# Masked attention in nine groups of key tiles instead of eight, with three buffers of exponentials instead of two

## The edit

The 26 key tiles are cut into nine groups, eight of three and one of two, instead of eight with a group of four at either end. `prob` and `prob_hl` get three buffers instead of two, each of three tiles. TensorE scores group g+2 in turn g instead of g+1, so a group is weighed three groups behind the latest scored one; the two score buffers stay, and as nine is odd they alternate by step as well. The max blocks are spread over nine turns, GpSimd's low half is that of group 4 instead of 3, the masks' pieces come a group later on ScalarE, and the reciprocal of a step's sums moves into turn 2 of the next step.

```diff
--- before.py
+++ after.py
@@ -60,19 +60,21 @@
 LOADS = ((0, 5), (5, 10), (10, CHUNKS))
 
 
-GROUPS = [4, 3, 3, 3, 3, 3, 3, 4]
+GROUPS = [3, 3, 3, 3, 3, 3, 3, 3, 2]
 FIRST = [sum(GROUPS[:g]) for g in range(len(GROUPS))]
 NG = len(GROUPS)
-assert sum(GROUPS) == TILES and NG % 2 == 0
+GCOLS = max(GROUPS) * C
+PROBS = 3
+assert sum(GROUPS) == TILES and NG % 2 == 1 and NG % PROBS == 0
 MAXCOLS = 512
 MAXBLOCKS = -(-N // MAXCOLS)
 PIECE = 2 * N // H
 
 
-WITH_GROUP = {6: (2, range(0, 1)), 7: (2, range(1, 3)), 8: (2, range(3, 5)), 1: (1, range(5, 7)),
-              2: (1, range(7, 9)), 3: (1, range(9, 11)), 4: (1, range(11, 13)), 5: (1, range(13, 14))}
+WITH_GROUP = {6: (2, range(0, 1)), 7: (2, range(1, 3)), 8: (2, range(3, 5)), 9: (2, range(5, 6)), 1: (1, range(6, 8)),
+              2: (1, range(8, 10)), 3: (1, range(10, 12)), 4: (1, range(12, 13)), 5: (1, range(13, 14))}
 assert 2 * MAXBLOCKS == 14
-POOL_GROUPS = (3,)
+POOL_GROUPS = (4,)
 DVE_GROUPS = tuple(g for g in range(NG) if g not in POOL_GROUPS)
 RING = 2 * MAXBLOCKS + 2
 assert RING % 2 == 0
@@ -363,8 +365,8 @@
                  spare[:, :].bitcast(BF16).rearrange("p (a n) -> p a n", a=2)]
         Q = sb("Q", [P, 2, H, C], F16)
         Q2 = sb("Q2", [P, 2, C], F16)
-        prob = sb("prob", [P, 2, 4 * C], F32)
-        prob_hl = sb("prob_hl", [P, 2, 2, 4 * C], F16)
+        prob = sb("prob", [P, PROBS, GCOLS], F32)
+        prob_hl = sb("prob_hl", [P, PROBS, 2, GCOLS], F16)
         stage = sb("stage", [P, 2, PIECE], F32)
         out_sb = sb("out_sb", [P, 2, 2, VW], F32)
         att = sb("att", [P, 2, 2 * DK], F32)
@@ -413,7 +415,7 @@
         def wait_low_half(eng, s, g):
 
             groups, done = (POOL_GROUPS, pool_lo_done) if g in POOL_GROUPS else (DVE_GROUPS, lo_done)
-            eng.wait_ge(done, s * len(groups) + groups.index(g) + 3)
+            eng.wait_ge(done, s * len(groups) + groups.index(g) + 1 + len(groups))
 
         @block.sync
         def _(sp):
@@ -482,9 +484,10 @@
         def _(g):
             g.memset(neg[:, :, :], 0.0).then_inc(const_p, 1)
             g.memset(lift[:, :], -MASKED).then_inc(const_p, 1)
+            g.memset(out_sb[:, :, :, :], 1.0).then_inc(const_p, 1)
 
             def low_half(s, group):
-                cols, i = GROUPS[group] * C, group % 2
+                cols, i = GROUPS[group] * C, group % PROBS
                 g.wait_ge(probs_done, s * NG + group + 3)
                 g.tensor_tensor(prob_hl[:, i, LO, 0:cols], prob[:, i, 0:cols], prob_hl[:, i, HI, 0:cols],
                                 ALU.subtract).then_inc(pool_lo_done, 1)
@@ -499,11 +502,11 @@
                     g.wait_ge(stored, (s - u) * 8 + 16)
                     g.tensor_tensor(o[:, :, 0:DK], o[:, :, 0:DK], o[:, :, DK + 1:VW], ALU.add).then_inc(att_sum, 1)
                     g.wait_ge(att_sum, s + 1)
-                    g.wait_ge(inv_done, s + 1)
+                    g.wait_ge(inv_done, s + 2)
                     g.tensor_tensor(att[:, :, u * DK:(u + 1) * DK], o[:, :, 0:DK],
                                     inv[:, u, :].unsqueeze(2).to_broadcast([P, 2, DK]), ALU.mult).then_inc(att_done, 1)
             g.sem_inc(att_done, 2)
-            g.sem_inc(pool_lo_done, 2)
+            g.sem_inc(pool_lo_done, len(POOL_GROUPS))
             over_pairs(g, pair_of_steps)
 
         @block.vector
@@ -511,7 +514,7 @@
             v.memset(Q2[:, :, :], 0.0).then_inc(const_v, 1)
             v.wait_ge(eye_in, 16)
             v.tensor_scalar(diag[:, :], prob[:, 0, 0:P], -1.0, 1e38, ALU.add, ALU.mult).then_inc(const_v, 1)
-            v.sem_inc(lo_done, 2)
+            v.sem_inc(lo_done, len(DVE_GROUPS))
 
             def block_max(n, parity, b):
 
@@ -533,7 +536,7 @@
                 n = s * NG + g
                 cols = GROUPS[g] * C
                 v.wait_ge(probs_done, n + 3)
-                v.tensor_tensor(prob_hl[:, g % 2, LO, 0:cols], prob[:, g % 2, 0:cols], prob_hl[:, g % 2, HI, 0:cols],
+                v.tensor_tensor(prob_hl[:, g % PROBS, LO, 0:cols], prob[:, g % PROBS, 0:cols], prob_hl[:, g % PROBS, HI, 0:cols],
                                 ALU.subtract).then_inc(lo_done, 1)
 
             def invert(s, u):
@@ -560,13 +563,13 @@
                         raise_diagonal(masks[parity][:, 1, bass.ds((c * 2 + tile) * C + tile * P, P)])
 
             v.wait_ge(const_v, 2)
-            v.wait_ge(const_p, 1)
+            v.wait_ge(const_p, 3)
             for b in range(2 * MAXBLOCKS):
 
                 mend(0, 0, b, (H // 2, H, H + H // 2))
                 block_max(0, 0, b)
             row_max(0)
-            for g in (6, 7, 8):
+            for g in (6, 7, 8, 9):
                 for b in WITH_GROUP[g][1]:
                     block_max(1, 0, b)
             low_half(0, 0)
@@ -590,16 +593,18 @@
                             low_half(s, g)
                         elif g == NG and more:
                             low_half(s + 1, 0)
-                    invert(s, u)
+                        if g == 2:
+                            invert(s - 1, 1 - u)
 
             over_pairs(v, pair_of_steps)
+            invert(CHUNKS * H - 1, 1)
 
         @block.scalar
         def _(a):
             a.wait_ge(eye_in, 16)
             a.activation(ident[:, :], prob[:, 0, 0:P], ACT.Copy)
             a.activation(identb[:, :], prob[:, 0, 0:P], ACT.Copy).then_inc(const_a, 1)
-            a.wait_ge(const_p, 2)
+            a.wait_ge(const_p, 3)
 
             def mask_piece(n, k, parity, turned):
 
@@ -614,17 +619,18 @@
                     a.activation(Q2[DK:P, u, tile * P:(tile + 1) * P], ring[DK:P, tile, 0:P],
                                  ACT.Copy).then_inc(row_done, 1)
 
-            def exponents(s, g):
+            def exponents(s, u, g):
                 n = s * NG + g
                 cols = GROUPS[g] * C
+                there = scores[:, (u + g) % 2, 0:cols]
                 a.wait_ge(scores_done, n + 2)
-                wait_low_half(a, *((s, g - 2) if g > 1 else (s - 1, g - 2 + NG)))
-                a.activation(prob[:, g % 2, 0:cols], scores[:, g % 2, 0:cols], ACT.Exp)
+                wait_low_half(a, *((s, g - PROBS) if g >= PROBS else (s - 1, g - PROBS + NG)))
+                a.activation(prob[:, g % PROBS, 0:cols], there, ACT.Exp)
                 a.wait_ge(used, n + 1)
-                a.activation(prob_hl[:, g % 2, HI, 0:cols], scores[:, g % 2, 0:cols], ACT.Exp).then_inc(probs_done, 1)
+                a.activation(prob_hl[:, g % PROBS, HI, 0:cols], there, ACT.Exp).then_inc(probs_done, 1)
 
             def copy_out(s, u):
-                a.wait_ge(used, s * NG + NG + 2)
+                a.wait_ge(used, s * NG + NG + PROBS)
                 a.wait_ge(att_done, s + 1)
                 a.activation(out_sb[:, u, :, :], outp[:, u, :, 0:VW], ACT.Copy).then_inc(out_copied, 1)
 
@@ -641,20 +647,22 @@
             a.sem_inc(out_copied, 2)
             a.wait_ge(const_v, 1)
             row_copy(0, 0)
-            exponents(0, 0)
+            exponents(0, 0, 0)
+            exponents(0, 0, 1)
 
             def pair_of_steps(step, c, pair, parity, nxt, last):
                 for u in range(2):
                     s = step + u
                     more = u == 0 or nxt is not None
-                    for g in range(1, NG):
-                        if g == 6 and more:
+                    for g in range(2, NG):
+                        if g == 7 and more:
                             row_copy(s + 1, 1 - u)
-                        exponents(s, g)
-                        if g in (1, 3) and not last:
-                            mask_piece(s + H, pair * 2 + u, 1 - parity, g // 2)
+                        exponents(s, u, g)
+                        if g in (2, 4) and not last:
+                            mask_piece(s + H, pair * 2 + u, 1 - parity, g // 2 - 1)
                     if more:
-                        exponents(s + 1, 0)
+                        exponents(s + 1, 1 - u, 0)
+                        exponents(s + 1, 1 - u, 1)
                     copy_out(s, u)
 
             over_pairs(a, pair_of_steps)
@@ -689,7 +697,7 @@
                     pe.wait_ge(row_done, s * 2 + 4)
                     pe.wait_ge(q2_in[u], 8 * (s - u) + 16)
                     pe.wait_ge(k2_in[u], 8 * (s - u) + 16)
-                o = scores[:, g % 2, i * C:(i + 1) * C]
+                o = scores[:, (u + g) % 2, i * C:(i + 1) * C]
                 pe.matmul(o, K[:, h, t * P:(t + 1) * P], Q[:, parity, h, :], start=True, stop=False)
                 pe.matmul(o, K2[:, u, t * P:(t + 1) * P], Q2[:, u, :], start=False, stop=False)
                 last = pe.matmul(o, identb[:, :], masks[parity][:, 1, t * C:(t + 1) * C], start=False, stop=True)
@@ -706,22 +714,22 @@
                 for tile in range(2):
                     at = slice(i * C + tile * P, i * C + (tile + 1) * P)
 
-                    pe.matmul(outp[:, u, tile, 0:VW], prob_hl[:, g % 2, HI, at], V[:, t, h, :],
```

(13 more changed lines are left out.)

## The computation

```python
def gnn(node_matrix, adjacency_matrix, Wks, Wqs, Wvs, Wo):      # 3327 nodes, 256 wide, 8 heads of 64
    adj = jnp.maximum(adjacency_matrix, jnp.eye(n))
    keys = jnp.einsum('nj,hjk->hnk', node_matrix, Wks)
    queries = jnp.einsum('nj,hjk->hnk', node_matrix, Wqs)
    values = jnp.einsum('nj,hjk->hnk', node_matrix, Wvs)
    atts = jnp.einsum('hqk,hmk->hqm', queries, keys) / key_dim ** 0.5
    atts = jax.nn.softmax(atts - 1e+16 * (1.0 - adj)[None], axis=-1)
    return jnp.einsum('hqm,hmk,hko->qo', atts, values, Wo)

def reference(x, adj, ...):
    x = x + gnn(layernorm(x), adj, ...)
    return x + mixture_of_experts(layernorm(x))      # top 2 of 8 experts, hidden 512
```

## The kernel as it stood

| | |
|---|---|
| median of 3 runs | 2561.36 us (2555.07 to 2562.56) |
| the profiled execution | 2561.47 us, span 2559.5 us |
| TensorE busy | 2188.5 us (86%) |
| VectorE busy | 1964.3 us (77%) |
| ScalarE busy | 1773.9 us (69%) |
| GpSimd busy | 557.3 us (22%) |

### Its profile

One profiled execution on the slowest core, in us unless ns is written; L12 is line 12 of the kernel. 1 busy time (PEld: TensorE's weight loads), 2 busy tenths in 40 slices (PEclk: granted clock), 3 DMA queues, 4 the chain that ended last, 5 costly groups with the idle time before them and its releaser, 6 DMA issues. The chain is left out here.

```text
span 2559.5 us, 76910 instructions
## 1 busy us (share of the span) xinstructions
PE 2188.5 (86%) x23837; PEld 1758.4 (69%) x23838; DVE 1964.3 (77%) x4517; ACT 1773.9 (69%) x2572; POOL 557.3 (22%) x510
## 2 busy tenths in 40 slices
PE   3848999999999999999999999999999955438886
PEld 2535777777777777777777777777777744326665
DVE  4528899899898998899998999889899847653332
ACT  2436888888887888788887888788887733313332
POOL 2001111111111111111111111111111148017775
PEclk9978999999999999999999999999999978568898
DMA  4662232322323223222332223232231154615664
GB/s 136 135 199 65 81 92 75 88 75 82 91 76 85 77 83 90 77 84 72 88 91 77 75 79 90 77 85 77 82 91 34 26 192 142 160 33 95 109 107 76
DMA packets 189576, 233.49 MB, mean 91 GB/s; under 512 B 78160, under 2 KB 147792, under 8 KB 189136
## 3 DMA queue, kind: packets, MB, share of 16 engines
q1 hardware_dynamic: 174032, 204.88, 29.8%
q0 software_dynamic: 15360, 26.22, 5.3%
HBM read 134.31 MB, written 29.88 MB: 64 GB/s over the span
## 5 line engine op out<-in xcount | busy, mean ns | idle before, releaser
L622 ACT ACTIVATE prob<-scores 128x768 f32<-128x768 f32 (+1 forms) x832 | 725.7, 872 | 164.0 <-PE scores L695 141.0
L536 DVE TENSOR_TENSOR prob_hl<-prob,prob_hl 128x768 f16<-128x768 f32 (+1 forms) x728 | 751.4, 1032 | 9.5 <-ACT prob_hl L624 9.4
L693 PE MATMUL scores<-Q,K 128*128 (+1 forms) x2704 | 741.8, 274 | 13.9 <-issue 3.2
L694 PE MATMUL scores<-Q,K 128*128 128x256 f16 x2704 | 740.2, 274 | 0.0
L624 ACT ACTIVATE prob_hl<-scores 128x768 f16<-128x768 f32 (+1 forms) x832 | 727.5, 874 | 1.4 <-PE outp L711 1.4
L523 DVE CUSTOM_DVE_ANT_0 ring<-ring,mask 128x512 f32<-128x512 f32 (+1 forms) x784 | 499.1, 672 | 135.2 <-PE ring L672 126.7
L709 PE MATMUL outp<-V,prob_hl 128*128 (+1 forms) x5408 | 588.0, 222 | 2.5 <-DVE prob_hl L536 2.1
L672 PE MATMUL ring<-K,Q 128*128 (+2 forms) x1456 | 492.5, 371 | 102.9 <-DVE blockmax L523 46.0
L711 PE MATMUL outp<-V,prob_hl 128*128 (+1 forms) x5408 | 566.1, 194 | 0.0
L709 PEld LDWEIGHTS outp<-V,prob_hl 128*128 128x128 f16 x5408 | 493.8, 98 | 14.3 <-DVE prob_hl L536 3.0
L711 PEld LDWEIGHTS outp<-V,prob_hl 128*128 128x128 f16 x5408 | 484.8, 99 | 20.3
(11 more groups left out here) (174 smaller groups left out, 2115.7 us busy)
## 6 DMA issues: line engine op xcount, KB each, us to landing
K<-K SPq DMA_DIRECT2D x104, 416.0 KB, 3.9
stage<-in_adj SPq DMA_DIRECT2D x97, 416.0 KB, 3.3
stage<-in_adj_t SPq DMA_DIRECT2D x97, 416.0 KB, 4.2
stage<-in_we POOLq DMA_DIRECT2D x16, 512.0 KB, 5.2
q_dram<-qk SPq DMA_DIRECT2D x52, 128.0 KB, 2.4
K<-qk SPq DMA_DIRECT2D x52, 128.0 KB, 2.4
Q<-q_dram SPq DMA_DIRECT2D x104, 64.0 KB, 3.3
att_dram<-att SPq DMA_DIRECT2D x52, 128.0 KB, 2.2
```

The source lines that it names most:

```text
L536: v.tensor_tensor(prob_hl[:, g % 2, LO, 0:cols], prob[:, g % 2, 0:cols], prob_hl[:, g % 2, HI, 0:cols], ALU.subtract).then_inc(lo_done, 1)
L622: a.activation(prob[:, g % 2, 0:cols], scores[:, g % 2, 0:cols], ACT.Exp)
L693: pe.matmul(o, K[:, h, t * P:(t + 1) * P], Q[:, parity, h, :], start=True, stop=False)
L694: pe.matmul(o, K2[:, u, t * P:(t + 1) * P], Q2[:, u, :], start=False, stop=False)
```

## Forecast, written ahead of the run

Three engines wait in turn in the attention loop, TensorE tightest. About 60% of its 85 us idle comes back, 51 us: 2561 less 51 is 2510 us, between 2468 and 2558.

## Measured

Slower: a run takes 3.6% more time than it did.

The changed kernel takes 2652.58 us (2651.28 to 2654.70) against 2561.96 us: a ratio of 1.0361, 95% interval 1.034 to 1.0383. It is about 91 us slower, where 51 us less were forecast.

What follows compares the result with a forecast made beforehand.

Steps and rivals of the forecast that it cites:

- 60% of TensorE's idle time comes back, 51 us: Attention loop: TensorE idles 85 us over the loop; the evener order wins back about 60%, much of it at ring waits.
- The groups of four tiles go, and a max block comes behind a group of two: Attention loop: four-tile groups hold ScalarE 1.03 us per exponential, not 0.81; one precedes the max block VectorE awaits 1.22 us.
- Two more exponentials cost 31 us on ScalarE, off the path: Each loop step: two more exponentials at about 0.15 us fixed cost, 0.3 us, on ScalarE, idle 96 us in 600.
- More slack behind the low halves: Weighing in the attention loop: it has one turn more of slack behind the low halves; no separate size given.
- The way to slower: Attention loop: ScalarE sets the pace, exponentials count in full, scores wait on bunched ones; 31 us more, 2592 us; slower 0.08.

## Looking back

### Why the prediction was wrong

**The step that failed.** The sum had one term, a gain: an evener order wins back 60% of TensorE's idle time, 51 us. That GpSimd's piece, moved from group 3 to group 4, would meet VectorE's next one wasn't in the prediction at all, so this cost stood at nothing. Instead of falling, TensorE's idle time grew from 27.6 to 59.1 us in a stretch of 600 us of the loop, and the kernel took 2652.6 us where 2510 were forecast.

**The main cause.** GpSimd's low half and VectorE's low half shut each other out, and the change moved them onto each other. VectorE's low half of group 3 typically took 2.1 us instead of 0.96, 111 us more in 95 of 104 steps, and TensorE waited 85.4 us for VectorE's low halves at the weighing, where it had waited 2.1. With one wait more, which lets GpSimd begin only when VectorE has finished that low half, the changed kernel took 2577.1 us instead of 2652.6. With all low halves on VectorE it took 2585.1. And a GpSimd sum that nobody waits for, put into the kernel before at the same kind of moment, slowed it by 29 us. The kernel before had the same two engines at the same kind of work, but GpSimd's piece fell under four max blocks that VectorE reads from PSUM, and they didn't clash: they overlapped for 162 us over its loop, with the blocks at 0.71 us each as elsewhere and GpSimd's piece at 1.65 us. In the changed kernel ScalarE is further ahead of VectorE. The exponentials of group 4 are there when VectorE is only beginning group 3, and GpSimd starts at once. Scoring two groups ahead brings this about: with nine groups and scoring one ahead, one low half took over 1.1 us instead of 95.

The Trainium skill, "SBUF — State Buffer", section "Who interferes with whom", has this case: a VectorE instruction with two SBUF inputs contends with a GpSimd instruction that reads SBUF, and "Issue order, not op shape, decides who blocks". The traces agree: 2.33 us on VectorE (instead of 0.96) where GpSimd had begun 0.13 us earlier, 2.47 us on GpSimd (instead of 1.65) where the two began within 0.01 us.

**The second cause.** The prediction counted the spreading of the fourteen max blocks over nine turns as gain. The spreading moved block 7 from turn 2 to turn 1, while the mask's pieces on ScalarE moved from behind group 1 to behind group 2. Block 7 of a new chunk needs the piece behind group 2 of the step that it is made in, so VectorE waited 1.85 us, twelve times, and the step around it grew by 2.7 us on average. With that block (and two others) a turn later, on top of the added wait, the time went from 2577.1 to 2557.5 us. With both repaired, the kernel is level with the one before (ratio 1.0012, 0.9996 to 1.0027): the two causes account for the whole loss.

**"60% of TensorE's idle time comes back, 51 us."** This gain failed by itself, too. With both causes repaired nothing was won: TensorE was busy 568.0 of 600 us, where it had been 572.4. The waits of its weight loads for a free ring bank did fall, from 86.6 to 43.5 us over the loop, but those of its matmuls hardly did, from 44.8 to 42.6 us, and the gaps of the weight loads ahead of the scores rose from 52.5 to 112.7 us, in 294 places instead of 153. What makes those gaps, which the profile puts down to issue, wasn't settled. The 60% was thin as well: of the 27.6 us idle in 600, the ring waits that it rested on were 14.4 us, about half, and all of them would have had to go.

**"The groups of four tiles go, and a max block comes behind a group of two."** This part held, but brought no time. VectorE's wait for the first max block behind a row maximum fell from 1.3 us to 0.75 us a step (in the kernel with both repairs). But its waits for max blocks together stayed, at 177.2 and 173.9 us over the loop, spread over 322 places instead of 176: the idle time moved from one place in the turn to others.

**"Two more exponentials cost 31 us on ScalarE, off the path."** The size was about right: ScalarE's exponentials grew from 1453.2 to 1489.0 us, 36 us. No run shows that they come out in the time, as the repaired kernel with its nine groups is not slower than the one with eight; no run measured them alone either.

**"More slack behind the low halves."** With the extra wait the weighing no longer waits for VectorE and the kernel took 2577.1 us; with nine groups and scoring one ahead it took 2646.1 us, although the low halves didn't clash there either. So the deeper order is of use within nine groups (some 30 of these 69 us lie in the step of each chunk that waits for the mask). But slack in counts of groups said nothing about who would be working at the same moment.

**The way to slower** was looked for in ScalarE's pace (2592 us). It was neither that mechanism nor that size: ScalarE was busy 489.7 of 600 us in the changed kernel, less than the 504.2 before. All prices in the sum were those of instructions as the old order let them run, and the price of a low half was not a property of the instruction alone.

### What to carry to other kernels

When a change shifts the order of VectorE and GpSimd, lay their timelines over each other first. Here a low half, which reads two SBUF operands, took nearly its own time plus what was left of the other engine's piece, and with a lead of 0.1 us GpSimd, off the critical path, took 1.4 us from the engine on it. A wait that lets it start late can be worth more than an early start: here one wait brought 75 us. When work is spread over turns anew, check for each piece the rarest thing that it depends on, and read the steps one by one: a loss in one step of eight doesn't show in the typical step.

### What the runs showed of the hardware

- Low halves from float32 on VectorE and on GpSimd did not slow each other evenly but ran nearly one after the other, whichever came first (0.96 to 2.33 us on VectorE, 1.65 to 2.47 us on GpSimd). The second always ended 0.15 us less than its own time after the first: 0.81 us on VectorE, 1.50 us on GpSimd. VectorE's max blocks, with one operand in PSUM and one in SBUF, ran under GpSimd's low half at their full pace (0.71 us with it and without it).
- Very small instructions were held up too: with the extra GpSimd sum in the kernel before, the scaling of the row maximum on VectorE (128x2) took 0.40 us instead of 0.17 in 72 of 104 steps, and ended 0.03 us after GpSimd's sum in each of them.
- A helper that works at the wrong moment can be worth less than none: the changed kernel was 67 us faster when GpSimd did no low half at all.
